# Turning the incidence by transposing transfers, v's rests ahead of the inverses, W2's rows on multiples of 128 bytes

## The chip, the cores and the metric

The kernel runs on one core of a Trainium2 chip. The metric is the device time of one execution in microseconds. TensorE (PE, with its weight loads PEld), VectorE (DVE), ScalarE (ACT) and GpSimd (POOL) run their own instruction streams side by side; SyncE (SP) issues the DMA transfers. They meet at semaphores alone.

## The reference

For each of 128 graphs, with 128 nodes, x of 128 x 256 and adj of 128 x 128:

```python
def hypergraph_conv(x, adj, W, b):
    H = (adj != 0).astype(x.dtype)
    w = adj.reshape(N, -1)[:, :C]
    xw = jnp.einsum('ncd,hd->nch', x, W)
    Dn = jnp.einsum('nce,ne->nc', H, w)
    Dn = jnp.where(Dn > 0, 1.0 / Dn, 0.0)
    Be = H.sum(axis=1)
    Be = jnp.where(Be > 0, 1.0 / Be, 0.0)
    m = Be[:, :, None] * jnp.einsum('nce,nch->neh', H, xw)
    out = Dn[:, :, None] * jnp.einsum('nce,neh->nch', H, m)
    return out + b
h = jax.nn.relu(hypergraph_conv(x, adj, W1, b1))
h = layer_norm(h, gamma, beta)
y = hypergraph_conv(h, adj, W2, b2)
x = _layernorm(x + (y + x), axis=-1)
```

W1 is 512 x 256, W2 256 x 512, all in float32.

## The kernel before

The graphs are worked in 32 groups of four. For each graph the incidence H is folded into one 128 x 128 matrix A = D H B H^T, which is used twice. Its square is a product of the turned incidence with itself, the edges' inverses B^-1 weighed in; the nodes' inverses D^-1 are multiplied in behind it, spread over all partitions by a trip through DRAM. Float32 products are made from a high part (F32R) and a rest: high x high, high x low, low x high.

The work on group g, by functions: `incidence` (VectorE, L701: adj != 0 as bf16, `inc_bf`, one buffer of four matrices), `turn_incidence` (TensorE, L1000: four bf16 transposes into the PSUM bank `ps_adj`), `copy_inc_t` (ScalarE, L551: PSUM to `inc_t_bf`, two buffers by the group's parity), `sums` (TensorE, L1026 and L1028: sums of H and of H^T with the edge weights; the first product that reads the turned incidence), `read_sums` and `inverses` (VectorE, L712 to L724: 1/D and 1/B), `spread_d_inv` (SP, L301 and L303: the nodes' inverses to DRAM, 2 KB, and back to all partitions, 256 KB), `split_inverses` and `weigh_high` (GpSimd, L406 to L415) with `weigh_edges` (ScalarE, L584): the weighed incidence in three bf16 parts; `square_incidence` (TensorE, L1043), `scale_at` (VectorE, L739: A in SBUF), `make_u` (TensorE, L1056: A x), `hidden` (TensorE, L1082: W1, 4 blocks of 6 products over 512 columns), `h_block`, `h_high`, `square` (ScalarE, L532 to L545), `h_low` (VectorE, L751), `second` (TensorE, L1122: W2, 4 graphs x 12 products over 256 or 258 columns; the two extra columns of `w2_hi` are ones and give h's sums), the squares (GpSimd L423 and L432, turned by TensorE L1091, summed by VectorE L757), `h_means`, `h_variances`, `h_scale` (VectorE, GpSimd L438), `v_rows` (VectorE, L787), `v_high` and `low_v` (ScalarE L568, VectorE L914: high part and rest of v), `mix` (TensorE, L1139: A v, three products for each graph, the third with the rest of v), `z_rows` to `z_shifts` (VectorE, GpSimd L445 and L448) and `normalise` (ScalarE, L599).

The groups are pipelined by hand. Iteration g of TensorE is: square of g+1, `sums` of g+2, `hidden` of g, `mix` of g-1 (half), `make_u` of g+1, turning of the incidence of g+3, `second` of g with the other half of `mix`, turning of the squares of g. The order on every other engine is written out in the same way in its `iteration`; VectorE's is: squares and h's variance of g-1, `incidence` of g+3, `scale_at` of g+1, v's rows of g-1 with `read_sums` of g+2 between the halves, `inverses` of g+2, `low_v`, `h_low`, z's part. The first and the last iteration have orders of their own (`first_iteration`, `last_iteration`), the middle ones run in a loop of two groups (`over_groups`). Waits are for counts of semaphores, `wait(engine, semaphore, count)`.

SP's iteration: load of adj of g+4, store of the output of g-2, `spread_d_inv` of g+2, load of x of g+2. All transfers are in one queue, in the order of issue.

In the last iteration the squares of the last group are summed by TensorE with a column of ones (`sum_last_squares`, L1099) into `ps_adj`.

## Time and profile before

| | us |
|---|---|
| median of 3 runs (lowest, highest) | 544.83 (542.86, 546.72) |
| the profiled execution | 544.63 |
| its span (first to last instruction) | 542.8 |

| engine | busy, us | share of the span |
|---|---|---|
| TensorE products | 529.0 | 97% |
| VectorE | 442.7 | 82% |
| ScalarE | 442.2 | 81% |
| GpSimd | 443.7 | 82% |

Times below are of that one execution, counted from the span's start. Products overlap on TensorE, so what a product costs there is the distance from its start to the next one's start, not its own duration.

### The profile page before, as it was taken

The numbers are of one execution on the slowest core, as the hardware profiler recorded it, in microseconds if no ns is written. First come the engines' busy times: TensorE is split into PE (matmuls) and PEld (weight loads), VectorE is DVE, ScalarE is ACT, GpSimd is POOL, SyncE is SP. The second block draws the span as 40 slices with busy tenths as digits, with TensorE's granted clock in tenths as the row PEclk, the third lists the DMA queues.
The fourth block names the chain that finished last, engine by engine and source line by source line (L and its number), as shares of the span: only waits on it lengthen the run. The fifth ranks groups of instructions, "written<-read, shape, count | busy, mean of one in ns | idle before, by whom it ended". The sixth has DMA issues, their size and how long they took to land. (4 is left out here: it accounts for less than half of the span.)

```text
span 542.8 us, 14054 instructions
## 1 busy us (share of the span) xinstructions
PE 529.0 (97%) x4130; PEld 494.0 (91%) x4130; DVE 442.7 (82%) x1050; ACT 442.2 (81%) x816; POOL 443.7 (82%) x487
## 2 busy tenths in 40 slices
PE   8899999999999999999999999999999999999993
PEld 7699999999999999999999999999999999999982
DVE  4667898878889788889878889888888978878886
ACT  4848998888988888889888899888888988887751
POOL 4568888889888888988888988888988888888553
PEclk9989999999999999999999999999999999999998
DMA  8124343234243234244234444324424413323112
GB/s 251 55 79 100 97 118 79 78 114 116 78 116 100 63 108 116 77 116 113 57 101 116 100 93 116 86 71 114 116 77 116 98 65 109 97 74 85 40 39 79
DMA packets 60777, 51.86 MB, mean 96 GB/s; under 512 B 6484, under 2 KB 56408, under 8 KB 60760
## 3 DMA queue, kind: packets, MB, share of 16 engines
q1 hardware_dynamic: 60760, 51.65, 34.8%
q8 instruction: 8, 0.13, 0.1%
q14 instruction: 9, 0.07, 0.0%
HBM read 34.80 MB, written 16.84 MB: 95 GB/s over the span
## 5 line engine op out<-in xcount | busy, mean ns | idle before, releaser
L1122 PE MATMUL ps_v<-w_hi,h_hi 128*128 128x258 f32 x512 | 135.5, 286 | 0.0
L1122 PE MATMUL ps_v<-w_lo,h_hi 128*128 128x256 f32 x512 | 133.1, 283 | 0.0
L532 ACT ACTIVATE h_sb<-hid,b_col 128x512 f32<-128x512 f32 x128 | 87.3, 683 | 48.8 <-PE hid L1082 48.7
L423 POOL TENSOR_TENSOR sq_pair<-h_sq 128x512 f32<-128x512 f32 x63 | 98.6, 1584 | 32.2 <-ACT h_sq L545 32.2
L1122 PE MATMUL ps_v<-w_hi,h_lo 128*128 128x258 f32 x512 | 105.6, 288 | 0.0
L1082 PE MATMUL hid<-u_hi,w_hi 128*128 128x512 f32 x256 | 102.9, 402 | 0.0
L1082 PE MATMUL hid<-u_hi,w_lo 128*128 128x512 f32 x256 | 99.8, 390 | 0.0
L1122 PEld LDWEIGHTS ps_v<-w_hi,h_hi 128*128 128x128 f32 x512 | 98.2, 192 | 0.1
L1122 PEld LDWEIGHTS ps_v<-w_lo,h_hi 128*128 128x128 f32 x512 | 97.0, 189 | 0.0
L599 ACT ACTIVATE out_sb<-z_sb,z_shift,z_rstd 128x256 f32<-128x256 f32 x120 | 62.5, 590 | 36.9 <-DVE z_shift L817 36.9
L751 DVE TENSOR_TENSOR h_lo<-h_sb,h_hi 128x1024 fp32r<-128x1024 f32 x64 | 86.2, 1346 | 4.2 <-ACT h_hi L540 4.1
L374 POOL TENSOR_TENSOR xb_sb<-x_sb,b_half 128x512 f32<-128x512 f32 x64 | 82.8, 1295 | 0.0
L1122 PEld LDWEIGHTS ps_v<-w_hi,h_lo 128*128 128x128 f32 x512 | 79.6, 191 | 0.1
L1082 PE MATMUL hid<-u_lo,w_hi 128*128 128x512 f32 x256 | 78.9, 389 | 0.0
L584 ACT ACTIVATE edge_inc<-inc_t_bf,inv_rest 128x128 bf16<-128x128 bf16 x232 | 70.9, 399 | 0.0
L540 ACT ACTIVATE h_hi<-h_sb 128x1024 fp32r<-128x1024 f32 x64 | 67.4, 1053 | 1.0
L545 ACT ACTIVATE h_sq<-h_sb 128x1024 f32<-128x1024 f32 x64 | 63.8, 1045 | 0.0
L1056 PE MATMUL hid<-at_sb,x_sb 128*128 128x128 f32 x496 | 60.5, 275 | 0.0
L1056 PEld LDWEIGHTS hid<-at_sb,x_sb 128*128 128x128 f32 x496 | 58.1, 192 | 0.0
L1082 PEld LDWEIGHTS hid<-u_lo,w_hi 128*128 128x128 f32 x256 | 48.1, 188 | 10.3 <-DVE u_lo L744 0.2
L787 DVE SCALAR_TENSOR_TENSOR v_sb<-ps_v,h_rstd,t_all 128x256 f32<-128x256 f32 x128 | 55.5, 476 | 1.5 <-issue 0.3
L1082 PEld LDWEIGHTS hid<-u_hi,w_hi 128*128 128x128 f32 x256 | 48.0, 188 | 9.4 <-ACT h_sb L532 0.4
(142 smaller groups left out, 1123.5 us busy)
## 6 DMA issues: line engine op xcount, KB each, us to landing
x_sb<-in_x SPq DMA_DIRECT2D x32, 512.0 KB, 6.1
out<-out_sb SPq DMA_DIRECT2D x30, 512.0 KB, 2.9
adj_sb<-in_adj SPq DMA_DIRECT2D x32, 256.0 KB, 6.1
d_inv_all<-d_inv_rows SPq DMA_DIRECT2D x30, 256.0 KB, 5.2
w_rows<-in_L_gnn_W SPq DMA_DIRECT2D x2, 512.0 KB, 5.5
out<-out_sb SPq DMA_DIRECT2D x3, 256.0 KB, 2.1
d_inv_rows<-d_inv SPq DMA_DIRECT2D x30, 2.0 KB, 1.4
gamma_all<-in_L_gnn_gamma SPq DMA_DIRECT2D x1, 256.0 KB, 6.8
```

The source lines that it names most:

```text
L374: nc.gpsimd.tensor_tensor(xb_sb[:, p, 2 * q:2 * q + 2], x_sb[:, p, 2 * q:2 * q + 2], b2_half[:, :, :], ALU.add).then_inc(xb_ready, 1)
L423: nc.gpsimd.tensor_tensor(sq_pair[:, i], h_sq[:, 2 * i], h_sq[:, 2 * i + 1], ALU.add).then_inc(pair_ready, 1)
L532: nc.scalar.activation(h_sb[:, hb], ps_hid[hb % 2][:, :], ACT.Relu, bias=b1_col[:, hb:hb + 1]).then_inc(h_ready, 1)
L540: nc.scalar.activation(h_hi[:, two], h_sb[:, two], ACT.Copy).then_inc(h_hi_ready, 1)
L545: nc.scalar.activation(h_sq[:, two], h_sb[:, two], ACT.Square).then_inc(sq_ready, 1)
L584: last = nc.scalar.activation(edge_inc[:, p, part, j], inc_t_bf[:, p, j], ACT.Copy, scale=inv_rest[:, part - 1, j:j + 1])
L599: nc.scalar.activation(out_sb[:, p, b], z_sb[:, b], ACT.Identity, scale=z_rstd[:, p, b:b + 1], bias=z_shift[:, p, b:b + 1]).then_inc(out_r ...
L751: nc.vector.tensor_tensor(h_lo[:, two], h_sb[:, two], h_hi[:, two].bitcast(F32), ALU.subtract).then_inc(h_lo_ready, 1)
L787: nc.vector.scalar_tensor_tensor(v_sb[:, b], ps_v[:, b, 0:d_in], h_rstd[:, b:b + 1], t_all[:, :], ALU.mult, ALU.add).then_inc(v_ready, 1)
L1056: last = nc.tensor.matmul(u_bank(k, off, db)[:, j * P:(j + 1) * P], x_sb[:, p, j, db * P:(db + 1) * P], at_sb[:, p, j], start=True, stop=True)
L1082: last = nc.tensor.matmul(acc[:, :], w[:, db, cols], u[:, db], start=(i == 0), stop=(i == len(terms) - 1))
L1122: last = nc.tensor.matmul(ps_v[:, b, 0:n], h[:, hb, nodes_b], w[:, hb, 0:n], start=(piece == 0 and i == 0), stop=(piece == 2 and i == 1))
```

## The change

The incidences of groups 2 to 31 are no longer turned by TensorE and copied by ScalarE: SP issues four transposing transfers for each group, from `inc_bf`, now with two buffers, straight into `inc_t_bf`. Groups 0 and 1 are turned as before. Groups 0 to 2 still get a float32 copy (`widen_inc_t` for group 2). All who waited for the copy of a group from 2 on wait for its transfers (`wait_inc_t`). `inverses` waits for the next group's incidence, and for the square that read the buffer that its transfers write, before it tells SP of the nodes' inverses. The two turnings go from TensorE's first iteration with the waits that ordered them, and one from each later iteration.

`low_v` of the first half stands ahead of `inverses`. In the first iteration `incidence` of group 3 stands ahead of `h_low`, and `inverses` of group 2 ahead of the second `h_low`. The last squares are turned by four transposes into `ps_adj` and summed by VectorE, and `z_variances` of the last but one group's second half stands behind v's rows. The rows of `w2_hi` are 288 elements long instead of 258, and the tensor stands behind `inc_t_bf`, ahead of the small ones.

```diff
-    WIDE = d_in + 2
+    WIDE, WIDE_ROW = d_in + 2, d_in + 32
...
+        w2_hi = sb("w2_hi", [P, HB, WIDE_ROW], F32R)
...
-        w2_hi = sb("w2_hi", [P, HB, WIDE], F32R)
-        inc_bf = sb("inc_bf", [P, G4, P], BF16)
+        inc_bf = sb("inc_bf", [P, 2, G4, P], BF16)
...
+        def by_dma(k, off):
+            return not (isinstance(k, int) and grp(k, off) < 2)
+        def wait_inc_t(eng, k, off):
+            if by_dma(k, off):
+                wait(eng, inc_t_in[off % 2], 16 * G4 * (k + off // 2))
+            else:
+                wait(eng, inc_t_ready, grp(k, off) + 1)
...
+            def turn_incidence(k, off):
+                p = off % 2
+                for j in range(G4):
+                    sp.dma_start(inc_t_bf[:, p, j], inc_bf[:, p, j], transpose=True).then_inc(inc_t_in[p], 16)
...
-                if exists(k, off + 4):
+                if first:
+                    for ahead in (2, 3):
+                        load_adj(k, ahead + 2)
+                        turn_incidence(k, ahead)
+                elif exists(k, off + 4) and not (isinstance(k, int) and g == 1):
                     load_adj(k, off + 4)
...
                     spread_d_inv(k, off + 2)
+                    if exists(k, off + 3) and not first:
+                        turn_incidence(k, off + 3)
...
@@ ScalarE, iteration
-                if exists(k, off + 3):
-                    copy_inc_t(k, off + 3)
...
@@ VectorE, inverses
                 wait(dve, inv_ready, g + 1)
+                if exists(k, off + 1) and not (isinstance(k, int) and g < 3):
+                    wait(dve, inc_ready, g + 2)
+                    wait(dve, s_done, g)
...
@@ VectorE, first_iteration
                 scale_at(k, off + 1)
+                incidence(k, off + 3)
                 h_low(k, off, 0)
...
-                h_low(k, off, 1)
-                incidence(k, off + 3)
                 read_sums(k, off + 2)
                 inverses(k, off + 2)
+                h_low(k, off, 1)
...
@@ VectorE, last_iteration
                 z_shifts(k, off - 1, (0,))
+                sum_squares(k, off)
                 h_means(k, off, (0,))
                 h_variances(k, off, (0,))
                 z_moments(k, off - 1, 1)
-                z_variances(k, off - 1, 1)
                 h_means(k, off, (1,))
                 h_variances(k, off, (1,))
                 v_rows(k, off, 0)
                 v_rows(k, off, 1)
+                z_variances(k, off - 1, 1)
...
@@ VectorE, iteration
                 v_rows(k, off - 1, 1)
+                low_v(k, off - 1, 0)
                 if exists(k, off + 2):
                     inverses(k, off + 2)
-                low_v(k, off - 1, 0)
...
@@ TensorE, square_incidence
-                elif exists(k, off + 1) and not (isinstance(k, int) and g == 0):
-                    wait(pe, inc_t_ready, g + 2)
...
@@ TensorE, first_iteration
                 turn_w2()
-                turn_incidence(k, off + 2)
...
                 second(k, off, 0, (0, 1))
-                turn_incidence(k, off + 3)
...
@@ TensorE, last_iteration
-                sum_last_squares()
+                turn_squares(k, off)
                 second(k, off, 3)
...
@@ TensorE, iteration
-                if exists(k, off + 3):
-                    turn_incidence(k, off + 3)
```

## Rows read from the trace of the kernel before

**Rows 1.** The page, busy time, share of the span, instructions of each engine.

```profile
PE 529.0 (97%) x4130; PEld 494.0 (91%) x4130; DVE 442.7 (82%) x1050; ACT 442.2 (81%) x816; POOL 443.7 (82%) x487
```

**Rows 2.** Instructions in order of time on TensorE: start us, duration us, what. Squares.

```profile
469.08 0.39 PE L1043 MATMUL ps_adj<-edge_inc,inc_t_bf 128*128 128x128 bf16 x4
...
485.16 0.44 PE L1043 MATMUL ps_adj<-edge_inc,inc_t_bf 128*128 128x128 bf16 x5
...
500.98 0.39 PE L1043 MATMUL ps_adj<-edge_inc,inc_t_bf 128*128 128x128 bf16 x4
```

**Rows 3.** The same view, around the turning of the incidence in a middle iteration.

```profile
268.69 0.39 PE L1000 MATMUL ps_adj<-ident_bf,inc_bf 128*128 128x128 bf16 x4
268.88 0.36 PE L1122 MATMUL ps_v<-w_hi,h_hi 128*128 128x258 f32 x1
269.09 0.28 PE L1122 MATMUL ps_v<-w_lo,h_hi 128*128 128x256 f32 x1
```

**Rows 4.** TensorE and SP in order of time; DMA issues: KB, us to landing.

```profile
259.73 0.83 PE L1043 MATMUL ps_adj<-edge_inc,inc_t_bf 128*128 128x128 bf16 x12
260.39 0.24 PE L1026 MATMUL ps_y<-count_w,inc_bf 128*128 128x3 bf16 x4
...
265.67 0.34 SPq L301 DMA_DIRECT2D d_inv_rows<-d_inv  x1
267.12 0.33 SPq L303 DMA_DIRECT2D d_inv_all<-d_inv_rows  x1
267.78 0.39 SPq L295 DMA_DIRECT2D x_sb<-in_x  x1
...
d_inv_all<-d_inv_rows SPq DMA_DIRECT2D x30, 256.0 KB, 5.2
...
adj_sb<-in_adj SPq DMA_DIRECT2D x1, 256.0 KB, 2.7
```

**Rows 5.** In order of time: VectorE, TensorE, GpSimd around v's rests and inverses.

```profile
265.05 0.15 DVE L718 TENSOR_SCALAR safe<-ps_v 128x8 f32<-128x8 f32 x1
...
265.56 0.71 DVE L914 TENSOR_TENSOR v_lo<-v_sb,v_hi 128x512 fp32r<-128x512 f32 x1
...
266.37 0.34 PE L1139 MATMUL ps_y<-v_lo,at_hi 128*128 128x256 f32 x1
...
253.62 3.25 POOL L423 TENSOR_TENSOR sq_pair<-h_sq 128x512 f32<-128x512 f32 x2 [0.25 <-ACT h_sq L545]
```

**Rows 6.** The start in order of time; last a stretch's busy times, clock, DMA share, GB/s.

```profile
25.22 0.28 PE L1122 MATMUL ps_v<-w_lo,h_hi 128*128 128x256 f32 x1
27.29 0.47 PE L1000 MATMUL ps_adj<-ident_bf,inc_bf 128*128 128x128 bf16 x4 [1.79 <-DVE inc_bf L701]
27.53 0.78 PE L1122 MATMUL ps_v<-w_hi,h_lo 128*128 128x258 f32 x2
...
22.68 1.29 DVE L889 TENSOR_TENSOR w_lo<-ps_v,w_hi 128x512 fp32r<-128x512 f32 x2 [0.20 <-ACT w_hi L638]
24.60 1.23 DVE L751 TENSOR_TENSOR h_lo<-h_sb,h_hi 128x1024 fp32r<-128x1024 f32 x1 [0.63 <-ACT h_hi L540]
...
27.30:30.70 3.40, 3.40 (x19) 3.40 (x20) 2.89 (x7) 2.42 (x7) 3.32 (x3) 0.53 0.02 1
```

**Rows 7.** TensorE in order of time: `mix` and `second` in a middle iteration.

```profile
253.55 0.28 PE L1139 MATMUL ps_y<-v_hi,at_hi 128*128 128x256 f32 x1
...
254.26 0.28 PE L1122 MATMUL ps_v<-w_hi,h_hi 128*128 128x258 f32 x1
...
254.98 0.28 PE L1122 MATMUL ps_v<-w_hi,h_hi 128*128 128x258 f32 x1
...
255.44 0.41 PE L1122 MATMUL ps_v<-w_hi,h_lo 128*128 128x258 f32 x2
...
259.29 0.60 PE L1091 MATMUL ps_v<-ident,sq_all 128*128 128x128 f32 x4
```

**Rows 8.** VectorE in order of time: the reduction of the squares in the last iteration.

```profile
517.09 0.70 DVE L757 TENSOR_REDUCE ps_v<-ps_v 128x4 f32<-128x512 f32 x1 [0.74 <-PE ps_v L1091]
```

More of the change, by code:

```diff
@@ L136, in hypergraph_block @@
         d_all_in = [sem(f"d_all_in{p}") for p in range(2)]
+        inc_t_in = [sem(f"inc_t_in{p}") for p in range(2)]
         ones_ready = sem("ones_ready")
@@ L412, in weigh_high @@
                 g, p = grp(k, off), off % 2
-                wait(pool, inc_t_ready, g + 1)
+                wait_inc_t(pool, k, off)
                 wait(pool, s_done, g - 1)
@@ L551, in copy_inc_t, with widen_inc_t @@
                 last = nc.scalar.activation(inc_t_bf[:, p], turned_inc(k, off)[:, 0:256].bitcast(BF16), ACT.Copy)
-                if isinstance(k, int) and g == 0:
+                if g == 0:
                     last.then_inc(first_inc_ready, 1)
-                if not in_parts(k, off):
-                    last = nc.scalar.activation(whole(k, off, 0), turned_inc(k, off)[:, 0:256].bitcast(BF16), ACT.Copy)
+                last = nc.scalar.activation(whole(k, off, 0), turned_inc(k, off)[:, 0:256].bitcast(BF16), ACT.Copy)
                 last.then_inc(inc_t_ready, 1)
+            def widen_inc_t(k, off):
+                wait_inc_t(act, k, off)
+                nc.scalar.activation(whole(k, off, 0), inc_t_bf[:, off % 2], ACT.Copy).then_inc(inc_t_ready, 1)
             def at_high(k, off):
@@ L577, in weigh_edges @@
                 g, p = grp(k, off), off % 2
-                wait(act, inc_t_ready, g + 1)
+                wait_inc_t(act, k, off)
                 wait(act, s_done, g - 1)
@@ L639, in first_iteration @@
                                          ).then_inc(w2_hi_ready, 1)
-                copy_inc_t(k, off + 2)
                 h_high(k, off, 1)
@@ L645, in first_iteration @@
                     u_high(k, off + 1, db)
-                copy_inc_t(k, off + 3)
+                widen_inc_t(k, off + 2)
                 weigh_edges(k, off + 2)
@@ L683, in iteration @@
                 u_high(k, off + 1, 0)
-                if exists(k, off + 3):
-                    copy_inc_t(k, off + 3)
                 u_high(k, off + 1, 1)
@@ L698, in incidence @@
                 wait(dve, adj_in[p], loads(k, off))
-                wait(dve, inc_turned, g)
-                wait(dve, sums_done, g)
-                nc.vector.tensor_scalar(inc_bf[:, :, :], adj_sb[:, p], 0.0, None, ALU.not_equal
+                if by_dma(k, off - 2):
+                    wait_inc_t(dve, k, off - 2)
+                else:
+                    wait(dve, inc_turned, g - 1)
+                wait(dve, sums_done, g - 1)
+                nc.vector.tensor_scalar(inc_bf[:, p], adj_sb[:, p], 0.0, None, ALU.not_equal
                                         ).then_inc(inc_ready, 1)
@@ L756, in sum_squares @@
                 wait(dve, sq_turned, g + 1)
-                nc.vector.tensor_reduce(q_sum, ps_v[:, :, 512 - P:512], AX.X, ALU.add).then_inc(q_summed, 1)
+                nc.vector.tensor_reduce(q_sum, turned_squares(k, off), AX.X, ALU.add).then_inc(q_summed, 1)
             def h_means(k, off, halves):
@@ L993, in turn_incidence @@
                 wait(pe, inc_ready, g + 1)
-                if isinstance(k, int) and g in (2, 3):
-                    pe.wait_ge(at_ready, 2)
-                    wait(pe, inc_t_ready, g)
-                else:
-                    wait(pe, at_ready, g - 1)
                 for j in range(G4):
-                    last = nc.tensor.transpose(turned_inc(k, off)[:, j * 64:(j + 1) * 64].bitcast(BF16), inc_bf[:, j],
+                    last = nc.tensor.transpose(turned_inc(k, off)[:, j * 64:(j + 1) * 64].bitcast(BF16), inc_bf[:, off % 2, j],
                                                ident_bf[:, :])
@@ L1008, in sums @@
                 else:
-                    wait(pe, inc_t_ready, g + 1)
+                    wait_inc_t(pe, k, off)
                 if isinstance(k, int) and g == 3:
@@ L1025, in sums @@
                 for j in range(G4):
-                    nc.tensor.matmul(ps_y[:, 3 * j:3 * j + 3], inc_bf[:, j], count_w[:, :], start=True, stop=True)
+                    nc.tensor.matmul(ps_y[:, 3 * j:3 * j + 3], inc_bf[:, off % 2, j], count_w[:, :], start=True, stop=True)
                 for j in range(G4):
@@ L1088, in turn_squares @@
                 wait(pe, sq_all_ready, g + 1)
-                turned = ps_v[:, :, 512 - P:512]
+                if not exists(k, off + 1):
+                    wait(pe, at_ready, g + 1)
+                turned = turned_squares(k, off)
                 for j in range(G4):
                     last = nc.tensor.transpose(turned[:, j], sq_all[:, j * P:(j + 1) * P], ident[:, :])
-                last.then_inc(sq_turned, 1)
-            def sum_last_squares():
-                pe.wait_ge(sq_all_ready, GROUPS)
-                pe.wait_ge(at_ready, GROUPS)
-                for j in range(G4):
-                    last = nc.tensor.matmul(last_q[:, j:j + 1], sq_all[:, j * P:(j + 1) * P], ones_sq[:, 0:1],
-                                            start=True, stop=True)
                 last.then_inc(sq_turned, 1)
```

13 lines of the change are left out of this document (6 added, 7 removed).

## The prediction

> **What bounds the kernel now.** I read the page first: its line of busy times shows TensorE busy for 97% of the span, the three others for about 82% each [rows 1]. So the reader is to look for what fills TensorE, and whether it ever waits. The instructions in order of time give the period: the first product of the incidence square (L1043) comes at 469.08 us and again at 485.16, 16.08 us later, and that is the spacing all through the loop (one pair of rows stands for 27, all between 16.08 and 16.13). One iteration is different: it holds no turning of an incidence (there is no group left to turn), and it takes 500.98 - 485.16 = 15.82 us [rows 2]. TensorE does not wait in a steady iteration; its products follow one another. So the kernel is bound by TensorE's instruction stream, over 30 iterations of 16.1 us between a start and an end of together 60 us. The profiled execution took 544.63 us, 1.83 more than its span of 542.8; the median of three is 544.83. I sum against 544.63.
>
> **Part 1: the turning leaves TensorE.** Per iteration four bf16 transposes go. They are issued from 268.69 to 268.88 us, 0.19 us, and the first product behind them takes 0.21 us to the next one (268.88 to 269.09) where its like takes 0.12: 0.28 us together [rows 3]. The iteration without them is shorter by 0.26 [rows 2]. I take 0.27. Groups 4 to 31 are turned in the steady loop, 28 of them: -7.6 us. ScalarE's copy of the turned incidence goes with it; ScalarE has slack, so that counts nothing for itself.
>
> In its place SP issues four transposing transfers of 32 KB per group, behind the two of the node weights and ahead of the load of x. The trace shows no transposing transfer, so its price is bounded. What would hide it: I count from S, the first product of an iteration's square (259.73). The node weights' small transfer is issued at 265.67 (S+5.9), the spread of 256 KB at 267.12 (S+7.4), and that lands 5.2 us later by the median [rows 4]. With the inverses 0.5 us later (part 2) the spread lands at about S+13.1. The transposes can be issued from about S+8.6, and the first reader of the turned incidence is `sums` of the next iteration, 0.66 us behind the first product of the square (260.39), at S + 15.8 + 0.7 = S+16.5. So four of them have 3.4 us behind the spread before anyone waits. Nearest rows: a plain load of 256 KB alone lands 2.7 us after its issue, and the smallest transfer (2 KB) 1.45 us (265.67 to 267.12, where the spread waits for it) [rows 4]. If the four run like plain ones they add 128 KB, under 2 us: no wait, price 0. If each has to land before the next begins, 4 x 1.45 = 5.8 us: past the slack. I take 0, by the 256 KB row, which is nearest in size to the four together, and keep the other end as a rival. SP itself loses four issues, at the 0.66 us that two plain issues stand apart (267.12 and 267.78), 2.6 us; the loads of x and adj behind them come that much later, and they are loads for the next iterations: `make_u` reads x at the end of the next one, `incidence` adj in the one after that. The store of the output is ahead of them in the queue.
>
> **Part 2: v's rests ahead of the inverses.** The end of the chain from the squares to `mix` is narrow: v's first rest runs 265.56 to 266.27, and the third product of `mix`, which waits for it, starts at 266.37: only 0.1 us of cover. With the iteration 0.27 shorter and that chain unchanged, TensorE would wait nearly 0.2 us each time. The move takes the three instructions of the inverses (265.05 to 265.56) out from in front of it [rows 5]: 0.5 us of new cover, so about 0.35 is left. What is late instead: the inverses, by 0.5, and behind them GpSimd's splitting and weighing, the node weights' transfers (counted in part 1) and nothing else soon. GpSimd waited 0.25 us for ScalarE's squares right behind the weighing in a dense iteration (idle before 253.62) [rows 5]; of 0.5 us, 0.25 would then be passed on to the pair sums, z's scale and h's scale, and eats most of the 0.35. I take 0 for this part: it keeps part 1 whole. Ends: -0.02 per iteration (a small wait of this kind that goes) and +0.15 (below, as a rival).
>
> **Part 3: the start.** Now TensorE stops after the product at 25.22 us until the transposes of group 3 at 27.29 (idle 1.79, for `inc_bf`), and the next product comes at 27.53. VectorE did W2's rests (22.68 to 23.97), h's second rest (1.23 from 24.60), incidence 3, sums and inverses, in this order [rows 6]. After the change: W2's rests to 23.97, sums and inverses 0.8 (the 0.5 of [rows 5], the read of the sums and the handovers), then h's second rest 1.2: TensorE goes on at about 26.05 instead of 27.53, -1.5 us. Two things may take from this. Incidence 3 now stands ahead of h's first rest, where VectorE waits for ScalarE anyway; by an estimate up to 0.5 late. And `sums` of group 2 now waits for transposing transfers issued from about 19.5 us (behind the load of adj that waits for incidence 2, the one of 2.7 us in [rows 4]); with four issues and 1.45 to 2.7 us from issue the last would land between 22.5 and 24.5, and is wanted by about 23.75, ahead of the product that W2's rests release. I take 0.25 off: -1.25, ends 0 and -1.5.
>
> The same stop is followed by the clock at half: between 27.30 and 30.70 us the granted clock is 0.53 [rows 6], mostly the 1.2 GHz level. 3.4 us at 0.53 is 3.4 x 0.47 = 1.6 us lost. Before it the engine had idled 1.8 us and more. With that cut to about 0.8 I take it that the clock stays up: -1.6, other end 0.
>
> **Part 4: W2's rows.** The products with the high halves read 258 columns per row of 1032 bytes, which start anywhere; after, rows are 1152 bytes and start on multiples of 128. From 254.26 to 259.29 are 42 products, 119.8 ns each. The products of `mix`, whose operands lie on round addresses, take (254.26 - 253.55)/6 = 118.3 ns for 256 columns; with two more columns in two of three, about 118.9. The fastest stretch of the same form is four in 0.46 us, 115 ns (254.98 to 255.44) [rows 7]. There are 1536 such products: 0.9 ns each make -1.4 us, 4.8 ns each -7.4; below, nothing. I take -1.4, by `mix`, the nearest form with aligned rows.
>
> **Part 5: the end.** The last squares were summed by eight small products; four transposes instead of them give TensorE half of that back, but VectorE gets a reduction of 0.70 us (as that at 517.09) in the chain that sets the end [rows 8]. It had idled before that for TensorE, and the variances of the group before it move to where it waits for `mix`. So v is 0.1 to 0.2 us earlier; but z's shift, ahead of the last moments, now waits for GpSimd's scale, which starts later by the moved variances. I take 0, ends -0.2 and +0.3.
>
> **The sum.** -7.6 + 0 - 1.25 - 1.6 - 1.4 + 0 = -11.85: 544.63 - 11.85 = 532.8 us. With the terms at their ends: 544.63 - (8.2 + 1.5 + 1.6 + 7.4 + 0.2) = 525.7 and 544.63 - 7.6 + 0.3 + 0.7 (small waits of the tighter loop) = 538.0.
>
> **Rivals.** (a) *The transfers set the pace; slower.* Place: `sums` on TensorE waits for the turned incidence. A wait of w in one iteration moves the next deadline by w but not the transfers, so the mean wait is (T - 3.4)/2, T being what the four take behind the spread. At T = 5.8 that is 1.2 us per iteration, 33.6 in 28, less the 11.85: 566 us. It decides against the change from T = 4.3 on, and about no change is T from 3.9 to 4.6. For it: four separate issues in one queue, of a kind that this trace does not hold. Against: 128 KB is half of a load that lands in 2.7 [rows 4]. Chance 0.15. (The Trainium skill, page "VectorE: DVE Perf Modes", section "The three transpose paths", puts a transposed 128x128 bf16 through DMA at 1309 ns and through TensorE at 390. Four in a row would be 5.2 us, and by that estimate the kernel would take about 558 us. Four of TensorE's transposes are issued here in 0.19 us [rows 3], so that table does not price a stream of them; whether it prices the transfers no row here shows. Page "Advanced Engine Details and Errata", section "X-Bar Transpose (TRN2)", says transposing transfers are as fast as plain ones, which is the other end.)
>
> (b) *GpSimd takes the freed time.* The inverses' delay is passed on in full and the quick and slow forms of its small instructions fall badly: v's rest is late by 0.15 us in each of 28 iterations, +4.2: 537.0. For it: only 0.25 us of idle between its weighing and its pair sums. Against: 0.5 us of new cover on VectorE. Chance 0.13.
>
> (c) *The start gives nothing*: the transfers of group 2 land after 25 us, the idle time and the half clock stay, and the rows of W2 bring nothing: 544.63 - 7.6 = 537.0. It joins (b) in time. Chance 0.10. That the change does not do what it says (the turning still bounds through another wait) stands in (a)'s middle: about 544, chance 0.05.
>
> **How the numbers follow.** The forecast holds 0.57, (b) and (c) 0.23, no change 0.05, (a) slower 0.15. The likeliest one's own range is 526 to 538. The range of 8 in 10 leaves out (a): 527 to 541. A measurement of this kernel tells about 1% (5.4 us) from no change: faster than 539.4 has 0.57 + 0.23 less a little = 0.79, within 1% 0.07, slower 0.14.
>
> **What would show it.** Right: L1043 comes every 15.8 us; no idle time before L1026; the transposing transfers land before the next square begins; no wait on v's rest in `mix`; after 27 us no half clock and TensorE's idle time there under 1 us; products with W2's high halves a nanosecond apart from before. Wrong: L1026 waits for a DMA with the period above 16 us (rival a); the third product of `mix` waits (rival b); `sums` of group 2 waits for the transfers past 24 us (rival c).

## The result, and the profile after

The kernel after takes 555.95 us (median of four, 554.07 to 559.34), the kernel before 544.69 in the same comparison: ratio 1.0213, 95% interval 1.015 to 1.0275. It is slower (whether by more than 2% the interval does not decide), against a forecast of 532.8 and outside its range. The profiled execution took 555.28 us, its span is 553.5. From the page of after, the line of busy times, and two of its DMA issues (KB where known, median us to landing):

```profile
PE 532.7 (96%) x4006; PEld 490.0 (89%) x4006; DVE 454.0 (82%) x1051; ACT 429.2 (78%) x786; POOL 454.4 (82%) x487
...
d_inv_all<-d_inv_rows SPq DMA_DIRECT2D x30, 256.0 KB, 4.3
inc_t_bf<-inc_bf SPq DMA_TRANSPOSE x120, 2.4
```

124 products are gone from TensorE and it is busy 3.7 us longer than in [rows 1]: a product behind a wait is listed longer (the pair at 276.76 us, behind a wait, with 0.51, its like at 277.59 with 0.41). The page does not say where the time went; the period does. TensorE in order of time, two squares of the steady loop, then the two around the iteration that never held a turning [rows 2]:

```profile
265.56 0.83 PE L1068 MATMUL ps_adj<-edge_inc,inc_t_bf 128*128 128x128 bf16 x12
...
281.87 0.72 PE L1068 MATMUL ps_adj<-edge_inc,inc_t_bf 128*128 128x128 bf16 x10
...
495.73 0.83 PE L1068 MATMUL ps_adj<-edge_inc,inc_t_bf 128*128 128x128 bf16 x12
...
511.69 0.83 PE L1068 MATMUL ps_adj<-edge_inc,inc_t_bf 128*128 128x128 bf16 x12
```

The spacing is 16.65 and 16.32 in turn, where before had 16.09 and I had forecast 15.8; the last one is 15.96, where before had 15.82. I split each span at the first and the last of the 29 squares, 28 spacings apart:

| span, us | up to the first square | 28 spacings, mean | behind the last square | sum |
|---|---|---|---|---|
| before | 50.60 | 16.085 | 41.84 | 542.8 |
| after | 51.16 | 16.447 | 41.81 | 553.5 |

So of 10.7 us, 28 x 0.362 = 10.1 are in the loop, 0.6 in the start, nothing in the end. What TensorE and the others wait for there, from the view of waits of after (us in total, times, longest):

```profile
POOL inv_bf L431 <- DVE inv L751: 47.2, 29, 1.8
...
PEld ps_v L1140 <- DVE h_lo L783: 12.1, 27, 1.2
POOL sq_pair L448 <- ACT h_sq L570: 12.0, 5, 5.1
...
DVE d_inv L756 <- DVE inv L751: 5.2, 26, 0.2
...
PE ps_y L1053 <- DMA inc_t_bf<-inc_bf: 2.9, 1, 2.9
```

The reader is to see three things. `sums` (L1053) waits for a transposing transfer once, in the start, and never in the loop: the transfers do not set the pace. TensorE waits 27 times, once in nearly every iteration, for the rest of h (`h_low`), the second of its two halves. And GpSimd, which waited 0.25 us or more for ScalarE's squares in each iteration [rows 5], does so five times in all; its only wait in a steady iteration is for the inverses. One iteration of VectorE and GpSimd in after, in order of time:

```profile
267.43 0.96 DVE L730 TENSOR_SCALAR inc_bf<-adj_sb 128x512 bf16<-128x512 f32 x1
...
269.30 0.88 DVE L818 SCALAR_TENSOR_TENSOR v_sb<-ps_v,h_rstd,t_all 128x256 f32<-128x256 f32 x2
...
270.97 0.69 DVE L945 TENSOR_TENSOR v_lo<-v_sb,v_hi 128x512 fp32r<-128x512 f32 x1
...
271.76 0.20 DVE L751 RECIPROCAL inv<-safe 128x8 f32<-128x8 f32 x1
272.17 0.16 DVE L756 SCALAR_TENSOR_TENSOR d_inv<-ps_v,inv 128x4 f32<-128x4 f32 x1 [0.20 <-DVE inv L751]
272.30 1.22 DVE L783 TENSOR_TENSOR h_lo<-h_sb,h_hi 128x1024 fp32r<-128x1024 f32 x1
...
274.04 0.69 DVE L945 TENSOR_TENSOR v_lo<-v_sb,v_hi 128x512 fp32r<-128x512 f32 x1
274.64 2.07 DVE L783 TENSOR_TENSOR h_lo<-h_sb,h_hi 128x1024 fp32r<-128x1024 f32 x1
...
282.34 0.70 DVE L789 TENSOR_REDUCE ps_v<-ps_v 128x4 f32<-128x512 f32 x1 [0.32 <-PE ps_v L1118]
```

```profile
268.07 1.20 POOL L463 TENSOR_TENSOR h_rstd<-h_var,minus_half 128x4 f32<-128x4 f32 x1
269.24 1.30 POOL L399 TENSOR_TENSOR xb_sb<-x_sb,b_half 128x512 f32<-128x512 f32 x1
272.05 0.20 POOL L431 TENSOR_TENSOR inv_bf<-inv,ones_sq 128x4 bf16<-128x4 f32 x1 [1.51 <-DVE inv L751]
272.33 1.25 POOL L433 TENSOR_TENSOR inv_rest<-inv,inv_bf 128x4 f32<-128x4 f32 x1
...
274.09 1.53 POOL L440 TENSOR_TENSOR edge_inc<-inc_t_bf,inv 128x512 bf16<-128x512 bf16 x1
275.59 3.53 POOL L448 TENSOR_TENSOR sq_pair<-h_sq 128x512 f32<-128x512 f32 x2
279.20 1.30 POOL L457 TENSOR_TENSOR sq_all<-sq_pair 128x512 f32<-128x512 f32 x1
...
283.16 1.29 POOL L399 TENSOR_TENSOR xb_sb<-x_sb,b_half 128x512 f32<-128x512 f32 x1
284.41 1.20 POOL L463 TENSOR_TENSOR h_rstd<-h_var,minus_half 128x4 f32<-128x4 f32 x1
```

First, a loop that closes outside TensorE (**loop G**). GpSimd works from 272.05 to the end of h's scale at 285.61 without a pause: 13.56 us. From the end of h's scale an iteration earlier (268.07 + 1.20 = 269.27) VectorE makes v's rows, then v's rest, then the inverses, and GpSimd starts again at 272.05: 2.78 us. Together 16.34, and the spacing here is 16.31. v's rest moved ahead of the inverses lies in those 2.78. In the next iteration the same sum is 3.09 + 13.56 = 16.65, again the spacing. But h's scale is not the only way round: in the 2.78, v's rows follow VectorE's own work just as closely as they follow h's scale, and the 3.09 begin after VectorE had waited 0.32 us for TensorE (282.34). So this sum shows that the loop has no slack, and not that h's scale alone holds it.

Second, the lengths. The same h_lo takes 1.22 us at 272.30 and 2.07 at 274.64. The second began while GpSimd's weighing (274.09 to 275.62) was under way: 275.62 + 1.21 is 276.83, and it ended at 276.71. The weighing itself began beside v_lo (to 274.73) and took 1.53; alone it takes 1.04 (below). GpSimd's pair sums begin beside h_lo and take 3.53 for two that take 1.29 each elsewhere. inv_rest began 0.03 us behind the first h_lo and took 1.25, to the end of h_lo, where its like takes 0.20. At these operations the two engines take turns: what starts second ends its own length after the other's end. Not at all of them: v's rows (269.30), which read PSUM, ran beside GpSimd's residual (269.24), and the residual kept its 1.30 us. The kernel before had two lengths as well: its second h_lo takes 1.82 us in every other iteration,

```profile
252.63 1.82 DVE L751 TENSOR_TENSOR h_lo<-h_sb,h_hi 128x1024 fp32r<-128x1024 f32 x1 [0.16 <-ACT h_hi L540]
```

and the sum of the prediction took h_lo's length as fixed. The Trainium skill, page "SBUF — State Buffer", section "SBUF: two separate sides", tells of a port pair shared by VectorE and GpSimd that is held as an exclusive lock for the whole instruction, against VectorE operations in a two-port mode or with two inputs in SBUF; h_lo and v_lo have two such inputs, and all the lengths above fit it within 0.2 us.

SP in order of time, one iteration of after:

```profile
255.96 0.34 SPq L313 DMA_DIRECT2D d_inv_rows<-d_inv  x1
257.42 0.33 SPq L315 DMA_DIRECT2D d_inv_all<-d_inv_rows  x1
257.79 4.92 SPq L322 DMA_TRANSPOSE inc_t_bf<-inc_bf  x4
263.06 0.39 SPq L307 DMA_DIRECT2D x_sb<-in_x  x1
```

Four transposing transfers hold SP for 4.92 us, 1.23 each against 0.37 for the plain issue ahead of them (257.42 to 257.79). With 2.4 us to landing the last is there by about 265, and `sums` wants it at 266.23: no wait. The 1309 ns that the Trainium skill (page "VectorE: DVE Perf Modes", section "The three transpose paths") gives for a transposed 128x128 bf16 through DMA is close to what one costs the issuing queue here.

The start of after: TensorE, then SP, then a stretch's clock (the number 0.50 is the granted clock) [rows 6]:

```profile
25.64 0.25 PE L1053 MATMUL ps_y<-count_w,inc_bf 128*128 128x3 bf16 x4 [2.87 <-DMA inc_t_bf<-inc_bf]
...
28.28 0.80 PE L1140 MATMUL ps_v<-w_hi,h_lo 128*128 128x258 f32 x2 [1.00 <-DVE h_lo L783]
...
19.46 5.00 SPq L322 DMA_TRANSPOSE inc_t_bf<-inc_bf  x4
...
28.30:31.40 3.10, 3.10 (x14) 3.10 (x15) 2.25 (x3) 0.66 (x2) 3.10 (x3) 0.50 0.13 22
```

TensorE waits 2.87 us for group 2's transfers and 1.00 for h's rest, and the clock is at the 1.2 GHz level for 3.1 us as it was before.

### The profile page after: what moved, and what is told of

Read it like the earlier page. It is cut to its first block and busy times, and to the rows that moved or that the text cites. A ratio compares the mean times of both kernels' runs of the same rounds, so it can differ in the third digit from the quotient of the medians.

```text
span 553.5 us, 13905 instructions
## 1 busy us (share of the span) xinstructions
PE 532.7 (96%) x4006; PEld 490.0 (89%) x4006; DVE 454.0 (82%) x1051; ACT 429.2 (78%) x786; POOL 454.4 (82%) x487
## 5 line engine op out<-in xcount | busy, mean ns | idle before, releaser
L1140 PE MATMUL ps_v<-w_hi,h_hi 128*128 128x258 f32 x512 | 137.0, 289 | 0.0
L448 POOL TENSOR_TENSOR sq_pair<-h_sq 128x512 f32<-128x512 f32 x63 | 108.4, 1741 | 12.1 <-ACT h_sq L570 12.0
L1140 PE MATMUL ps_v<-w_hi,h_lo 128*128 128x258 f32 x512 | 107.4, 292 | 6.3 <-DVE h_lo L783 6.0
L783 DVE TENSOR_TENSOR h_lo<-h_sb,h_hi 128x1024 fp32r<-128x1024 f32 x64 | 103.4, 1615 | 1.3 <-ACT h_hi L565 0.4
L1140 PEld LDWEIGHTS ps_v<-w_hi,h_lo 128*128 128x128 f32 x512 | 79.5, 191 | 12.4 <-DVE h_lo L783 12.1
L1081 PE MATMUL hid<-at_sb,x_sb 128*128 128x128 f32 x496 | 64.6, 281 | 0.0
L1081 PEld LDWEIGHTS hid<-at_sb,x_sb 128*128 128x128 f32 x496 | 59.6, 191 | 1.8
```

Source lines behind the costliest of these rows:

```text
L448: nc.gpsimd.tensor_tensor(sq_pair[:, i], h_sq[:, 2 * i], h_sq[:, 2 * i + 1], ALU.add).then_inc(pair_ready, 1)
L783: nc.vector.tensor_tensor(h_lo[:, two], h_sb[:, two], h_hi[:, two].bitcast(F32), ALU.subtract).then_inc(h_lo_ready, 1)
L1081: last = nc.tensor.matmul(u_bank(k, off, db)[:, j * P:(j + 1) * P], x_sb[:, p, j, db * P:(db + 1) * P], at_sb[:, p, j], start=True, stop=True)
L1140: last = nc.tensor.matmul(ps_v[:, b, 0:n], h[:, hb, nodes_b], w[:, hb, 0:n], start=(piece == 0 and i == 0), stop=(piece == 2 and i == 1))
```

## The experiments

All times are medians; each ratio is against the kernel before on the same chip (544.3 to 544.6). "Spacing" is the mean of the 28 distances between the squares, "first square" the start of the first of them in us. In after and its eight variants with group 2 turned by transfers the first square comes anywhere from 50.0 to 52.6, so a difference of 2 us there can't be put down to an edit; in the four with group 2 turned by TensorE it comes at 47.5 to 48.3.

| run | us | ratio [95%] | spacing | first square |
|---|---|---|---|---|
| a_lowv_back | 548.13 | 1.0055 [1.0025, 1.0085] | 16.180 | 51.03 |
| b_lowv_moved | 549.78 | 1.009 [1.0068, 1.0113] | 16.278 | 50.58 |
| a_rows_back | 554.79 | 1.0178 [1.015, 1.0206] | 16.441 | 52.31 |
| b_rows | 545.12 | 1.0012 [0.999, 1.0034] | 16.110 | 50.64 |
| a_lowv_hscale | 539.48 | 0.991 [0.9875, 0.9945] | 15.879 | 52.60 |
| a_hscale | 560.77 | 1.0292 [1.025, 1.0333] | 16.590 | 51.87 |
| a_lowv_wait_early | 545.94 | 1.0022 [0.9999, 1.0045] | 16.092 | 50.01 |
| a_start_pe | 552.11 | 1.0157 [1.0115, 1.02] | 16.453 | 47.50 |
| a_all | 537.41 | 0.9865 [0.9809, 0.9921] | 15.881 | 48.17 |
| b_hscale | 544.37 | 0.9996 [0.9971, 1.0022] | 16.077 | 49.47 |
| a_half_xb | 546.80 | 1.0053 [1.0033, 1.0072] | 16.179 | 52.32 |
| a_fix | 537.26 | 0.9886 [0.986, 0.9913] | 15.904 | 48.25 |
| a_half_weigh_late | 547.85 | 1.0075 [1.005, 1.0099] | 16.189 | 50.09 |
| a_weigh_late | 560.16 | 1.0315 [1.0277, 1.0353] | 16.620 | 50.04 |
| a_best | 537.06 | 0.9873 [0.9846, 0.99] | 15.869 | 48.21 |

**a_lowv_back**: the kernel after, v's rest behind the inverses again. **b_lowv_moved**: the kernel before with v's rest ahead of the inverses, the move of the change alone. The lines are the edit of a_lowv_back; b_lowv_moved has them the other way round.

```diff
                 v_rows(k, off - 1, 1)
-                low_v(k, off - 1, 0)
                 if exists(k, off + 2):
                     inverses(k, off + 2)
+                low_v(k, off - 1, 0)
```

> The changed kernel with low_v behind inverses again, all else of the change kept. Order theory (the move makes the inverses late, and closes a loop inverses, GpSimd's splitting and weighing, pair sums, h's scale, v's rows, low_v, inverses that is longer than TensorE's iteration): squares every 15.8 to 16.0 us, 534 to 541 us in all, GpSimd idle again ahead of its pair sums. Traffic theory (the transposing transfers in flight slow VectorE's and GpSimd's instructions, the second h_low 2.07 us instead of 1.2): squares still every 16.3 to 16.6 us, 553 to 557 us, whatever the order.

> The kernel before with only low_v moved ahead of inverses; no transposing transfer in it. Order theory: squares every 16.3 to 16.7 us, 551 to 560 us, the second h_low near 2 us and TensorE waiting for it. Traffic theory, and the prediction as it stood: no change or a gain of under 1 us, 543 to 546.

The place of v's rest costs 7.8 us in the kernel after and 5.5 in the kernel before, where I had put 0. Both times lie outside what the order theory expected (548.1 against 534 to 541, 549.8 against 551 to 560), so the direction is shown and the size was missed. The traffic theory is out: the kernel before has no transposing transfer, and with the move its second h_lo takes 2.03 us beside the weighing. VectorE and GpSimd of b_lowv_moved:

```profile
255.35 2.03 DVE L751 TENSOR_TENSOR h_lo<-h_sb,h_hi 128x1024 fp32r<-128x1024 f32 x1
```

```profile
254.76 1.53 POOL L415 TENSOR_TENSOR edge_inc<-inc_t_bf,inv 128x512 bf16<-128x512 bf16 x1
```

VectorE and GpSimd of a_lowv_back in order of time, and its waits:

```profile
255.16 1.21 DVE L783 TENSOR_TENSOR h_lo<-h_sb,h_hi 128x1024 fp32r<-128x1024 f32 x1
```

```profile
253.65 1.04 POOL L440 TENSOR_TENSOR edge_inc<-inc_t_bf,inv 128x512 bf16<-128x512 bf16 x1
255.49 2.04 POOL L448 TENSOR_TENSOR sq_pair<-h_sq 128x512 f32<-128x512 f32 x1 [0.80 <-ACT h_sq L570]
```

```profile
PEld ps_y L1157 <- DVE v_lo L945: 7.9, 26, 0.5
```

With the inverses 0.6 us earlier the weighing is over before the second h_lo begins: 1.04 and 1.21 us, and GpSimd has its pause before the pair sums back. (Turns are still taken elsewhere: the second v_lo takes 1.38 us, the pair sum above 2.04.) But 548.1 is still not 533: now the third product of `mix` waits for v's rest, 0.3 us in each iteration, as the prediction feared for an unchanged order. The move had been made against a real wait, and cost more than the wait.

**a_rows_back**: the kernel after, w2_hi 258 wide in its old place. **b_rows**: the kernel before with the wide rows in their new place alone. One line of b_rows' edit; the tensor moves too:

```diff
-    WIDE = d_in + 2
+    WIDE, WIDE_ROW = d_in + 2, d_in + 32
```

> The changed kernel with w2_hi at 258 elements a row and back behind the small tensors. If aligned rows save 0.9 ns a product and TensorE were the bound: 1.4 us slower than the changed kernel. Order theory: TensorE is not the bound there, so no difference beyond 1 us. If the place of the rows is worth more (up to 7 us by the bound of the prediction) it shows here as slower.

> The kernel before with only w2_hi changed: 288 elements a row, behind inc_t_bf. There TensorE is the bound, so a saving shows: 1.4 us faster by the prediction (543.3), squares every 16.05 us; without effect of the place: 544.7 and 16.09 us.

No gain in either. The interval of b_rows holds no difference, that of a_rows_back overlaps with the interval of after; the spacing of b_rows is 0.025 us longer than before's.

**a_lowv_hscale** and **a_hscale**: GpSimd's scale of h ahead of its first residual, with v's rest back behind the inverses and with it ahead.

```diff
-                residual(k, off, 0)
                 h_scale(k, off - 1, (0, 1))
+                residual(k, off, 0)
                 residual(k, off, 1)
```

> The changed kernel with low_v behind the inverses again, and with GpSimd's h_scale ahead of the first residual instead of behind it. Loop theory (hidden's end, h_high, square, GpSimd's pair sums up to h_scale, v_rows, inverses, low_v, the third product of mix is 16.2 us long, and the 15.8 us of TensorE's instructions are shorter): h's scale starts 0.5 to 0.7 us earlier, mix no longer waits, squares every 15.8 to 15.9 us, 538 to 541 us in all (the start stays 0.4 us later than before). Traffic theory (the transposing transfers slow the other engines): mix still waits, squares every 16.1 us or more, 546 to 549.

> The changed kernel as it is, only with GpSimd's h_scale ahead of the first residual. Loop theory: the loop through inverses, splitting, weighing, pair sums and h_scale loses 0.5 to 0.7 of its 16.5 us, so squares every 15.9 to 16.0 us; the second h_low still overlaps the weighing and takes 2 us, which costs TensorE up to 0.4 us each time: 16.0 to 16.2 us and 542 to 548 us in all. Traffic theory: 553 to 557 us.

The first has a spacing of 15.88, near the 15.8 that part 1 had forecast: 15.87 in nearly every iteration, the same as in its last, where nothing is left to wait for. GpSimd of a_lowv_hscale in order of time:

```profile
245.22 1.28 POOL L463 TENSOR_TENSOR h_rstd<-h_var,minus_half 128x4 f32<-128x4 f32 x1 [0.85 <-DVE h_var L810]
246.48 2.54 POOL L399 TENSOR_TENSOR xb_sb<-x_sb,b_half 128x512 f32<-128x512 f32 x2
248.99 0.19 POOL L431 TENSOR_TENSOR inv_bf<-inv,ones_sq 128x4 bf16<-128x4 f32 x1
```

h's scale now waits for VectorE's variance and not for the residual, so loop G is open. The edit does a second thing: the residual no longer lies beside `incidence`, which stands ahead of v's rows on VectorE and now takes 0.43 us instead of 0.96 and 0.70 in turn. Which of the two gives how much was not separated. The second missed: I had expected 542 to 548 and it is the slower of the two, 560.8. VectorE of a_hscale, then its GpSimd:

```profile
256.98 1.14 DVE L945 TENSOR_TENSOR v_lo<-v_sb,v_hi 128x512 fp32r<-128x512 f32 x1
...
261.19 2.07 DVE L783 TENSOR_TENSOR h_lo<-h_sb,h_hi 128x1024 fp32r<-128x1024 f32 x1
```

```profile
253.76 1.29 POOL L463 TENSOR_TENSOR h_rstd<-h_var,minus_half 128x4 f32<-128x4 f32 x1 [0.84 <-DVE h_var L810]
255.03 2.55 POOL L399 TENSOR_TENSOR xb_sb<-x_sb,b_half 128x512 f32<-128x512 f32 x2
```

The residuals, pushed behind h's scale, run from 255.03 to 257.58, and v's rest has to take its turn behind them: 1.14 instead of 0.69 us, and the inverses behind it. Loop G is open here too (GpSimd waits 0.84 us before h's scale), but a second loop is closed (**loop V**): h's scale, v's rows, v's rest, inverses, h_lo 2.07, TensorE's third product and the rest of `second`, the variance, h's scale. TensorE's weight loads wait 19.4 us for h_lo in this run against 12.1 in after. That loop V is what sets the pace here is read from this trace; no run opens it in this kernel. An edit that gives 8.7 us in one order takes 4.8 in the other.

**a_lowv_wait_early**: a_lowv_back with the two added waits of `inverses` ahead of its first instruction.

```diff
+                if exists(k, off + 1) and not (isinstance(k, int) and g < 3):
+                    wait(dve, inc_ready, g + 2)
+                    wait(dve, s_done, g)
                 wait(dve, sums_read, g + 1)
...
                 wait(dve, inv_ready, g + 1)
-                if exists(k, off + 1) and not (isinstance(k, int) and g < 3):
-                    wait(dve, inc_ready, g + 2)
-                    wait(dve, s_done, g)
```

> The changed kernel with low_v behind the inverses, and the two new waits of the inverses moved from ahead of the nodes' inverses to ahead of their first instruction. If the idle 0.16 us between the reciprocal and the nodes' inverses is the price of these waits, it goes, and v's rest is 0.15 us earlier: squares 0.15 us closer than the 16.2 us of the kernel with low_v back, 4 us faster than that, 544. If it is a delay of another kind: no change, 548.

-2.2 us, about half of the 4 that I had expected. The idle time of 0.20 before `d_inv` (272.17 in after, 26 times in its waits) stands for the handling of three waits where before had one: `d_inv` starts 0.24 us behind the reciprocal in before, 0.41 in after, and 0.24 again in this run. Ahead of the first instruction of the inverses the waits cost less. This run is also nearly part 1 alone, in the old order: spacing 16.092 against 16.085. Taking the turning off TensorE gives nothing by itself.

**a_start_pe**: the kernel after with group 2 turned by TensorE and copied by ScalarE, as before.

```diff
         def by_dma(k, off):
-            return not (isinstance(k, int) and grp(k, off) < 2)
+            return not (isinstance(k, int) and grp(k, off) < 3)
...
-                wait(eng, inc_t_in[off % 2], 16 * G4 * (k + off // 2))
+                wait(eng, inc_t_in[off % 2], 16 * G4 * (k + off // 2 - (1 - off % 2)))
...
-                        turn_incidence(k, ahead)
+                        if ahead == 3:
+                            turn_incidence(k, ahead)
...
@@ ScalarE, first_iteration
+                copy_inc_t(k, off + 2)
...
-                widen_inc_t(k, off + 2)
...
@@ TensorE, turn_incidence
+                if isinstance(k, int) and g == 2:
+                    pe.wait_ge(at_ready, 2)
+                    wait(pe, inc_t_ready, g)
...
@@ TensorE, first_iteration
                 turn_w2()
+                turn_incidence(k, off + 2)
```

> The changed kernel with group 2 turned by TensorE and copied by ScalarE as before, groups 3 to 31 by transfers. Here sums of group 2 waits 2.87 us for the fourth transposing transfer, since each holds SP for 1.27 us. If that is the cause, that wait goes, TensorE's idle time in the start is about 0.8 us and the clock stays at full speed: the square of group 2 comes 2.5 to 3 us earlier than in the changed kernel, 553 us in all. If the clock falls again all the same: 1 to 1.5 us earlier, 554.5.

3.8 us faster than after, and all of it is in the start (first square 47.50 against 51.16). TensorE of a_start_pe:

```profile
23.54 0.25 PE L1057 MATMUL ps_y<-count_w,inc_bf 128*128 128x3 bf16 x4 [0.64 <-ACT z_sb L580]
...
25.97 0.51 PE L1144 MATMUL ps_v<-w_hi,h_lo 128*128 128x258 f32 x2 [0.62 <-DVE h_lo L784]
```

The waits of 2.87 and 1.00 us have become 0.64 and 0.62, and the granted clock from 24.0 to 31.3 us is 1.00.

**a_all**: after with v's rest back, h's scale ahead, the waits early and group 2 turned by TensorE. **b_hscale**: the kernel before with h's scale ahead of the residual.

> The kernel after with four edits at once: low_v back behind the inverses, h_scale ahead of GpSimd's first residual, the two new waits ahead of VectorE's run of the inverses, group 2 turned by TensorE. My theory: with low_v back and h_scale ahead TensorE sets the pace again, so the products of the square stand 15.83 to 15.89 us apart (15.87 in the run with the first two edits), the early waits then add nothing, as the inverses are no longer late (they gave 0.09 us per iteration where the loop through GpSimd was the bound), and the first square begins near 47.5 us instead of 51.2 or 52.6. Sum: 539.5 - (4 to 5) = 534 to 536 us. Rival 1: the early start only moves the wait elsewhere: 539 to 540. Rival 2: the early waits hold VectorE up in front of the inverses where TensorE is the bound: spacing over 15.95 and 538 or more.

> The kernel before with one edit: h_scale ahead of GpSimd's first residual. My theory: TensorE with its turning in it is the bound there (spacing 16.09 without a wait), so an earlier v is worth nothing: spacing 16.05 to 16.12, time 543.5 to 545.3 us. What the same edit gave with the turning gone (539.5 against 548.1) then belongs to the turning's leaving. Rival: the edit is a gain by itself, and the whole of the 539.5 comes from it: spacing 15.9, 538 to 540 us.

b_hscale shows what is the turning's: in before the edit is worth nothing (16.08, TensorE is the bound there), with the turning gone and v's rest in its old place it is worth 8.7 us. a_all came 1.4 us above its range: the start held to 48.17, the spacing to 15.88, and the part behind the last square is 42.5 instead of a_lowv_hscale's 41.4. Why the end differs was not looked into further, nor why a_lowv_hscale's start is 1.6 us longer than a_lowv_back's.

**a_half_xb**: the kernel after with half of the first residual's columns left out from group 2 on.

```diff
-                nc.gpsimd.tensor_tensor(xb_sb[:, p, 2 * q:2 * q + 2], x_sb[:, p, 2 * q:2 * q + 2],
-                                        b2_half[:, :, :], ALU.add).then_inc(xb_ready, 1)
+                w = d_in // 2 if q == 0 and not (isinstance(k, int) and g < 2) else d_in
+                nc.gpsimd.tensor_tensor(xb_sb[:, p, 2 * q:2 * q + 2, 0:w], x_sb[:, p, 2 * q:2 * q + 2, 0:w],
+                                        b2_half[:, :, 0:w], ALU.add).then_inc(xb_ready, 1)
```

> The kernel after with one edit: from group 2 on, GpSimd adds the bias to only half the columns in its first residual of an iteration, so half of that addition is left out of the output (some 0.65 us of its 1.29). low_v stays ahead of the inverses. My theory: low_v ahead costs what it does because it stands in a loop through GpSimd (inverses, the splits, weighing, pair sums, residual, scale of h, v's rows, low_v, inverses) that has no idle time. 0.65 us off that loop brings it from 16.45 under TensorE's 15.85: spacing 15.85 to 15.95, 538 to 543 us. Rival: VectorE's own order is what costs (0.7 us more ahead of the inverses on an engine that runs a chain), GpSimd only follows: spacing 16.35 to 16.45, 552 to 556 us. Between them: spacing 16.1 would say that GpSimd's stretch stays longer by its overlap with VectorE.

Between the theories: 9 us faster than after with VectorE's order untouched, so its order is not the whole cost and GpSimd's residual is in a loop that bounds; but 16.18 and not 15.9. Only the order is untouched, though: with half a residual `incidence` takes 0.43 us, where it took 0.96 and 0.70, as in the two runs with h's scale ahead:

```profile
248.85 0.43 DVE L731 TENSOR_SCALAR inc_bf<-adj_sb 128x512 bf16<-128x512 f32 x1
```

So the 9 us may come by GpSimd's shorter stretch or by VectorE's, and no run parts the two. h_lo is still 2.06 us here, TensorE's weight loads wait 7.5 us for it, and h's scale now sometimes waits for the variance: with loop G shortened by 0.55, loop V is next.

**a_fix**: after with v's rest back, h's scale ahead, group 2 turned by TensorE (the edits shown above).

> The kernel after with three edits: low_v back behind the inverses, h_scale ahead of the first residual, group 2 turned by TensorE; the two new waits stand where the kernel after has them. It is the run with four edits (537.4, spacing 15.88, second half of the iterations with VectorE's and GpSimd's operations overlapping) less the early waits. Theory: without the early waits the spacing is 15.87 as in the run with the first two edits, and the first square begins 4 to 5 us earlier than there (52.6): 534.5 to 536 us. Rival: the early waits were worth something here too, or the early start cannot be kept: 538 to 540 us.

537.26, 1.3 us above its range and level with a_all (537.41): the early waits are worth nothing once TensorE is the bound. The early start is kept.

**a_weigh_late** and **a_half_weigh_late**: GpSimd's weighing behind its first pair sum, in after and in a_half_xb.

```diff
                     split_inverses(k, off + 2)
-                    weigh_high(k, off + 2)
                 add_pair(k, off, 0)
+                if exists(k, off + 2):
+                    weigh_high(k, off + 2)
```

> The run with half of the first residual left out (546.8, spacing 16.34 and 16.06, second split of h still 2.05 us instead of 1.21) with one more edit: GpSimd's weighing of the turned incidence goes behind its first pair sum, so that it no longer lies between VectorE's last v_lo and its second h_lo. Theory: VectorE and GpSimd do such operations one after the other, never at once; h_lo waited for the weighing to end (2.05 - 1.21 = 0.84 us), and TensorE for h_lo. Behind the pair sum the weighing meets nothing of VectorE's: h_lo falls to 1.21 to 1.25, TensorE's wait before the third product with h_lo goes, and spacing falls to 15.87 to 15.98: 539 to 543 us. Rival: the slower h_lo has slack and GpSimd's remaining stretch (now no shorter) is what is left: spacing stays at 16.1 to 16.3, 545 to 549 us.

> The kernel after with one edit, nothing left out: the weighing behind the first pair sum. Theory: h_lo 1.21 to 1.25 and no wait of TensorE for it (0.3 to 0.4 us per iteration less), but GpSimd idles before the pair sum and does the weighing behind it: its stretch up to the scale of h ends 0.25 us later, which with the whole residual in front of that scale takes 0.1 to 0.3 back. Spacing 16.15 to 16.45, 547 to 555 us. Rival: the wait for h_lo was the whole cost: 16.0 or less, 542 us. Rival: GpSimd's stretch is the whole cost: 16.5 or more, over 556 us.

VectorE of a_weigh_late, and its GpSimd:

```profile
259.61 1.22 DVE L784 TENSOR_TENSOR h_lo<-h_sb,h_hi 128x1024 fp32r<-128x1024 f32 x1
```

```profile
260.46 1.52 POOL L448 TENSOR_TENSOR sq_pair<-h_sq 128x512 f32<-128x512 f32 x1 [1.36 <-ACT h_sq L571]
261.95 1.04 POOL L440 TENSOR_TENSOR edge_inc<-inc_t_bf,inv 128x512 bf16<-128x512 bf16 x1
```

The turn-taking came as foretold: with the weighing out of the way h_lo takes 1.22 and the weighing 1.04. The time did not: 560.2, slower than after, and a_half_weigh_late 547.9, no faster than a_half_xb. TensorE's wait for h_lo is gone and the time is lost elsewhere: `sums` starts 0.81 us behind the first product of the square (249.62 to 250.43) where it was 0.67 in after, and the 16 products of `make_u` take 2.25 us where they took 1.98 (272.69 in after). GpSimd idles 1.36 us in front of the pair sum and has the 1.04 still to do, so its stretch from ScalarE's squares to z's shift and h's scale ends later. The rival of both expectations, that GpSimd's stretch is what costs, is the one whose times held: taking the wait for h_lo away alone buys nothing.

**a_best**: a_fix with w2_hi 258 wide in its old place.

> The run a_fix (537.3, spacing 15.95 and 15.87, first square at 48.25) with the rows of W2's high halves 258 wide again, in their old place. Theory: the wide rows cost 0.035 us per iteration in the products with W2 (15.85 against 15.81 in the iteration without turning, in the run of before with them alone): 536 to 537 us, spacing 15.85 to 15.9, and the sixteen products w_hi,h_hi take 1.96 instead of 2.00 us. Rival: no part of the time is theirs: 537 to 537.5 and the same spacing.

Spacing 15.869 against 15.904, as expected from the 0.035 us per iteration; the median is 537.06 against 537.26, which the intervals do not tell apart. It is the best of the runs, 1.3% faster than the kernel before, and 4 us above the forecast.

## Why the prediction was wrong

**What bounds the kernel.** TensorE bounded the kernel before: b_hscale, where a loop outside it is opened, stays at 16.08. The step that failed is the next one, that a loop shortened by 0.27 us follows. I had seen the narrow place (0.1 us of cover in front of `mix`) and treated it as one chain with an end; it is a loop, and it closes over GpSimd in 16.1 us. a_lowv_wait_early shows the length (turning gone, old order, 16.092), a_lowv_hscale that it runs over GpSimd (one edit of GpSimd's order brings a_lowv_back's 16.180 to 15.879).

**Part 1, -7.6.** Right as a price of TensorE's work, wrong as a gain: 0 alone, and with h's scale moved 28 x (15.869 - 16.085) = -6.0 in a_best. The transfers are hidden in the loop, as said. SP loses 4.92 us per group to them, not 2.6; nothing in the loop needed it.

**Part 2, 0.** This is the step that turned the sign. Its "of 0.5 us, 0.25 would then be passed on" took GpSimd's pause as cover. The delay of the inverses is also not the 0.5 us of their own length but that of the v's rest put ahead of them, 0.6 (270.97 to 271.57 in after). The move costs 0.19 us per iteration alone (b_lowv_moved) and 0.27 here (after against a_lowv_back), 7.8 us. I had counted the delay once, from inverses to v; v's rest stands in the way from v to the inverses, so it is paid in each turn. And I had all durations as fixed, while the delay brings h_lo to run beside the weighing: 2.07 us for 1.21.

**The added waits** in `inverses` had no term. By a_lowv_wait_early they cost 0.09 us per iteration, 2.2 us, in the old order; with TensorE as the bound (a_all against a_fix) nothing.

**Part 3, -2.85.** Measured +0.56, which is within the scatter of the first square. The terms were right in kind: with group 2 turned by TensorE the start is 3.1 us shorter than before's (47.50 against 50.60; 2.4 in the three other such runs) and the half clock is gone. The step that failed is the landing of group 2's transfers between 22.5 and 24.5; they were issued from 19.46 as foreseen, but 1.25 us apart, and `sums` went on at 25.64. Rival (c) had this.

**Part 4, -1.4.** No gain; the spacing grows by 0.025 (b_rows) to 0.035 us (a_fix against a_best). Rows on multiples of 128 bytes did not bring the 0.9 ns a product.

**Part 5, 0.** The part behind the last square is 41.81 us against 41.84.

**The rivals.** (a) had a figure of 558 beside it, near the 556 measured, and is false all the same: no transfer is waited for in the loop. A time that fits shows no mechanism. (b) had the engine, GpSimd, but 0.15 us per iteration where it is 0.36, and the wait falls on the second h_lo, not on the third product of `mix`. The chance of 0.14 for slower rested on (a) alone, and (b) had been given no slower end.

**What stays open.** How the 0.36 us divide between loop G and loop V: opening either one alone gave half or less (a_half_xb), and one experiment on each side (a_hscale, a_weigh_late) made it worse. Nor is it known how much of what the edits of GpSimd give comes by VectorE's shorter `incidence`. Shown is that with both relieved, by v's rest back and h's scale ahead, TensorE sets the pace again.

## What to carry to other kernels

Before pricing work taken off the bounding engine, walk each chain that returns to itself in one iteration and add it up; the gain is the distance to the longest of them, and here it was nil. An instruction moved to mend one wait is paid wherever the loop passes it, so ask which loop it enters, not whose pause covers it. When two engines take turns at an operation, a shift by half a microsecond changes durations: look for the same instruction with two lengths in the trace before summing (here h_lo, 1.21 and 1.82 us in the trace of before).

## What the runs showed of the hardware

I had not expected that a transposing transfer of a 128x128 bf16 matrix holds the issuing queue for 1.23 to 1.27 us, three times a plain issue, though each lands in 2.4 us. Nor that VectorE and GpSimd exclude each other so fully where VectorE's operands are in SBUF: h_lo's 1.21 became 2.07, v_lo's 0.69 became 1.14 or 1.38, `incidence`'s 0.43 became 0.96, GpSimd's 0.20 became 1.25; v's rows, which read PSUM, were not held up. Nor that semaphore waits already met cost VectorE 0.17 us between two small instructions.
